# Scale broadcasts read from SBUF, the down matrix's scales taken late on ScalarE and VectorE, the second norm's inverse refined on VectorE

**Profiler page.** The page is one execution under the profiler, slowest core; times in us unless marked ns, Lnnn a source line. Parts: engine busy times, 40 slices in busy tenths (PEclk is TensorE's granted clock), DMA queues, the critical chain, the costliest instruction groups (busy, mean ns, idle before and its releaser), DMA issues.

```text
span 158.3 us, 1867 instructions; the slowest of 8 cores (152.2 to 158.3 us)
## 1 busy us (share of the span) xinstructions
PE 115.2 (73%) x648; PEld 57.6 (36%) x648; DVE 116.8 (74%) x158; ACT 96.9 (61%) x94; POOL 22.5 (14%) x31
## 2 busy tenths in 40 slices
PE   0376767830699790396997699699749999899991
PEld 0464232520673230132433234343323453454540
DVE  0367889930899840845995996899199899999952
ACT  3035986999008129996647729557975986636500
POOL 1200070410069996000000000000000000000000
PEclk9996999996599999659999999999999999999999
DMA  3899999609999999999999999999999999990011
GB/s 113 226 247 334 333 314 321 241 13 198 267 300 315 288 283 276 282 312 240 229 227 222 241 225 247 233 244 242 240 245 245 226 231 207 226 202 28 2 66 66
DMA packets 11689, 35.61 MB, mean 225 GB/s; under 512 B 1568, under 2 KB 2976, under 8 KB 11680
## 3 DMA queue, kind: packets, MB, share of 16 engines
q1 hardware_dynamic: 11392, 35.43, 86.8%
q10 hardware_dynamic: 288, 0.07, 0.4%
HBM read 33.66 MB, written 1.84 MB: 224 GB/s over the span
## 4 chain that ended last, share of the span: by engine, by line
DMA 37%; ACT 17%; PE 13%; DVE 11%; POOL 9%; issue 8%; SPq 4%; DVEq 0%; ACTq 0%; POOLq 0%
DMA raw<-in_packed 20%; PE ps L862 11%; DMA wdq<-in_ctx 9%; ACT nibs L459 7%; DVE wdq L667 7%; ACT nibs L454 4%; DMA s_bc<-s_store 4%; DMA s_store<-s_parts 4%; SPq L326 3%; POOL ln L397 2%; ACT hT L481 2%; POOL late L381 2%; DVE nibs L649 1%; POOL sc L407 1%; PE ps L884 1%
## 5 line engine op out<-in xcount | busy, mean ns | idle before, releaser
L667 DVE TENSOR_TENSOR wdq<-nibs,s_bc 128x2048 f16<-128x2048 int16 (+4 forms) x64 | 75.5, 1231 | 7.3 <-DMA s_bc<-s_store 7.3
L862 PE MATMUL ps<-wdq,xT 128*128 128x512 f16 (+1 forms) x288 | 61.8, 375 | 24.0 <-DVE wdq L667 24.0
L454 ACT ACTIVATE nibs<-raw 128x2048 int16<-128x2048 int32 (+3 forms) x20 | 31.8, 1589 | 33.9 <-DMA raw<-in_packed 27.6
L862 PEld LDWEIGHTS ps<-wdq,xT 128*128 128x128 f16 x288 | 28.3, 103 | 56.3 <-issue 21.7
L459 ACT CAST nibs<-raw 128x2048 int16<-128x2048 int32 (+3 forms) x20 | 31.3, 1563 | 0.0
L862 PE MATMUL ps<-wdq,hT 128*128 128x512 f16 x132 | 29.5, 379 | 0.4 <-DVE wdq L667 0.3
L862 PEld LDWEIGHTS ps<-wdq,hT 128*128 128x128 f16 x132 | 12.6, 98 | 15.2 <-DVE wdq L667 1.4
L691 DVE TENSOR_TENSOR late<-late 128x512 f16<-128x512 f32 (+2 forms) x7 | 3.9, 565 | 11.5 <-ACT late L473 11.5
L649 DVE TENSOR_SCALAR nibs<-nibs 128x2048 int16<-128x2048 int16 (+3 forms) x20 | 11.6, 582 | 0.8 <-ACT nibs L459 0.8
L430 ACT ACTIVATE wdq<-wdq,cst 128x1024 int32<-128x1024 f32 (+1 forms) x9 | 10.1, 1142 | 3.0 <-DMA wdq<-in_ctx 2.9
L810 PE MATMUL ps<-ones 128*128 128x128 f16 x88 | 6.8, 250 | 6.4 <-DMA x<-in_x 6.4
(11 more groups left out here) (79 smaller groups left out, 62.0 us busy)
## 6 DMA issues: line engine op xcount, KB each, us to landing
raw<-in_packed SPq DMA_DIRECT2D x28, 512.0 KB, 12.4
s_bc<-s_store SPq DMA_DIRECT2D x20, 512.0 KB, 15.3
wdq<-in_ctx SPq DMA_DIRECT2D x7, 512.0 KB, 12.6
late<-in_scales SPq DMA_DIRECT2D x2, 512.0 KB, 12.8
s_store<-s_parts SPq DMA_DIRECT2D x2, 512.0 KB, 7.2
raw<-in_packed SPq DMA_DIRECT2D x4, 256.0 KB, 9.7
raw<-in_packed SPq DMA_DIRECT2D x4, 192.0 KB, 13.7
x<-in_x SPq DMA_DIRECT2D x1, 512.0 KB, 5.5
```

The lines of the kernel that those rows point to most:

```text
L454: nc.scalar.activation(nibs[:, u % NIB_SLOTS, 0, 0:flat(u)], src, ACT.Copy, scale=1.0 / 16, bias=-7.5 / 16).then_inc(high_ok, 1)
L667: nc.vector.tensor_tensor(dst, src, by, ALU.mult).then_inc(weighed, 1)
L862: ins = nc.tensor.matmul(ps[:, acc_bank(u), 0:n], turned[:, row, tile + kk, :], w, start=(first and kk == 0), stop=(last and kk == chi - 1))
```

**Old kernel.**

| | before |
|---|---|
| median of 3 runs | 159.61 us |
| the profiled execution's own time | 160.06 us |
| its span (slowest core, core 7) | 158.3 us |
| spans of the 8 cores | 152.2 to 158.3 us |
| VectorE busy | 116.8 us (74%) |
| TensorE busy | 115.2 us (73%) |
| ScalarE busy | 96.9 us (61%) |
| GpSimd busy | 22.5 us (14%) |
| moved by DMA | 35.61 MB, mean 225 GB/s |
| HBM read, written | 33.66 MB, 1.84 MB |

**Reference program.**

```python
def fake_quant(x, scale, zp):
    q = jnp.clip(jnp.round(x / scale + zp), 0., 255.)
    return (q - zp) * scale

def dequant_q40(w, s, out_features, in_features):   # GROUP = 64
    msb = w >> 4
    lsb = (w & 15 ^ 8) - 8
    g = jnp.concatenate([msb, lsb], axis=1).reshape(-1, GROUP)
    return (g * s[:, None]).reshape(out_features, in_features)

# x: (2, 512, 1024), ctx: (2, 1024, 1024); W1, W3: (2752, 1024), W2: (1024, 2752), packed two nibbles to an int32
x = x + matmul(fake_quant(layernorm(x), s1, z1), fake_quant(ctx, s2, z2))
y = layernorm(x)
a = einsum('bsd,hd->bsh', y, W1)
b = einsum('bsd,hd->bsh', y, W3)
x = x + einsum('bsh,dh->bsd', silu(a) * b, W2)
```

**Patch.** The scratch in HBM goes, with its three stores: a unit's broadcast reads its 16 rows from s_parts in SBUF and waits for the splits themselves. The down matrix's scales are loaded after the attention, into aT, which is free then; their greatest value is taken on VectorE after unit 1, the power of two follows in units 1 to 6, and the split is made straight from the loaded values, by ScalarE in unit 7 and VectorE in unit 8. GpSimd no longer has block 2. The four operations that refine the second norm's inverse, and the two that follow, are issued on VectorE after half of unit 1. GpSimd's zeroing of the pads waits for less.

```diff
@@ -64,7 +64,7 @@
 S_BLOCKS = UP_BLOCKS + 1
-SCALE_COLS = S_BLOCKS * NIBS * BANK
+SCALE_COLS = UP_BLOCKS * NIBS * BANK
 S_ROWS = 16
...
@@ -162,8 +162,9 @@
         silu_a = late[:, h_cols + 2 * BANK:h_cols + 4 * BANK].rearrange("p (s n) -> p s n", s=2)
-        s_raw = late[:, 0:SCALE_COLS].rearrange("p (b j n) -> p b j n", b=S_BLOCKS, j=NIBS)
+        s_raw = late[:, 0:SCALE_COLS].rearrange("p (b j n) -> p b j n", b=UP_BLOCKS, j=NIBS)
         xn = late[:, SCALE_COLS:SCALE_COLS + D]
+        s_raw_down = aT[:, :, :, :].rearrange("p i k t -> p (i k t)").bitcast(F32).rearrange("p (j n) -> p j n", j=NIBS)
...
@@ -258,6 +256,9 @@
             return (I2, FACD_LOW)[nib]
+        def s_cells(b):
+            return s_raw[:, b, :, :] if b < UP_BLOCKS else s_raw_down
...
@@ -290,33 +291,29 @@
+            def split_ready(b):
+                sp.wait_ge(s_hi_ok, NIBS * (b + 1))
+                if b == 1:
+                    sp.wait_ge(s_lo_ok, NIBS)
+                else:
+                    sp.wait_ge(s_lo0_ok, NIBS if b == 0 else 2 * NIBS)
             def spread(u):
-                b = scale_slot(u)[1]
-                sp.wait_ge(s_stored[b], 16)
+                quad, b = scale_slot(u)
+                split_ready(b)
                 if u >= S_SLOTS:
...
                     sp.wait_ge(weighed, weighed_to(u - S_SLOTS, 1, 1))
-                quad, b = scale_slot(u)
                 r0 = scale_row(quad, u % 2 if u < UP_UNITS else DOWN[u - UP_UNITS][1])
-                src = s_store[b:b + 1, r0:r0 + S_STEP * (S_ROWS - 1) + 1:S_STEP, :].rearrange("b p n -> p b n")
+                src = s_parts[r0:r0 + S_STEP * (S_ROWS - 1) + 1:S_STEP, b:b + 1, :, :].rearrange("p b j n -> p b (j n)")
                 sp.dma_start(s_bc[:, u % S_SLOTS, :, :].rearrange("p j n -> p (j n)"),
...
-            def store_scales(b):
-                sp.wait_ge(s_hi_ok, NIBS * (b + 1))
-                if b == 0:
-                    sp.wait_ge(s_lo0_ok, NIBS)
-                else:
-                    sp.wait_ge(s_lo_ok, NIBS * b)
-                rows = slice(0, scale_rows(b))
-                sp.dma_start(s_store[b, rows, :], s_parts[rows, b, :, :].rearrange("p j n -> p (j n)")
-                             ).then_inc(s_stored[b], 16)
             def load_scales(b, rows):
-                sp.dma_start(s_raw[0:rows, b, :, :], scales[0:rows, b, :, :]).then_inc(scales_in[b], 16)
+                sp.dma_start(s_cells(b)[0:rows, :, :], scales[0:rows, b, :, :]).then_inc(scales_in[b], 16)
...
@@ -324,21 +321,18 @@
                 sp.dma_start(ctx_land[:, t, c0:c1], ctx_rows[:, t, c0:c1]).then_inc(ctx_in_s[i], 16)
-            load_scales(UP_BLOCKS, P)
             load_unit(0)
...
             load_unit(RAW_SLOTS - 1)
-            store_scales(0)
             for u in range(RAW_SLOTS):
...
                 spread(u)
-                if u == RAW_SLOTS + 1:
-                    store_scales(1)
-                if u == RAW_SLOTS + 3:
-                    store_scales(UP_BLOCKS)
                 if u == RAW_SLOTS:
+                    sp.wait_ge(attn_done, 2)
+                    load_scales(UP_BLOCKS, P)
                     sp.dma_start(ident16[:, :], ident16_in).then_inc(ident16_in_s, 16)
...
@@ -373,50 +367,37 @@
-                pool.wait_ge(fac_ok, 1 if b < UP_BLOCKS else 2)
+                pool.wait_ge(fac_ok, 1)
                 pool.wait_ge(smax_ok, b + 1)
...
                     factor = sc[rows, scale_factor(b, nib):scale_factor(b, nib) + 1]
-                    nc.gpsimd.tensor_tensor(s_raw[rows, b, nib, :], s_raw[rows, b, nib, :],
+                    nc.gpsimd.tensor_tensor(s_cells(b)[rows, nib, :], s_cells(b)[rows, nib, :],
                                             factor.to_broadcast([scale_rows(b), BANK]), ALU.mult).then_inc(s_scaled, 1)
...
                 rows = slice(0, scale_rows(b))
-                pool.wait_ge(s_scaled, NIBS * b)
+                pool.wait_ge(s_scaled, NIBS)
                 for nib in range(NIBS):
                     pool.wait_ge(s_hi_ok, NIBS * b + nib + 1)
-                    nc.gpsimd.tensor_tensor(s_parts[rows, b, nib, BANK:2 * BANK], s_raw[rows, b, nib, :],
+                    nc.gpsimd.tensor_tensor(s_parts[rows, b, nib, BANK:2 * BANK], s_cells(b)[rows, nib, :],
                                             s_parts[rows, b, nib, 0:BANK].bitcast(BF16), ALU.subtract).then_inc(s_lo_ok, 1)
...
-            pool.wait_ge(rstd_ok, 1)
-            link(nc.gpsimd.tensor_tensor(l(TMP), l(RSTD), l(VAR), ALU.mult))
-            link(nc.gpsimd.tensor_tensor(l(TMP), l(TMP), l(RSTD), ALU.mult))
-            link(nc.gpsimd.tensor_scalar(l(TMP), l(TMP), -0.5, 1.5, ALU.mult, ALU.add))
-            link(nc.gpsimd.tensor_tensor(l(RSTD), l(RSTD), l(TMP), ALU.mult))
-            nc.gpsimd.tensor_tensor(l(SAR), l(RSTD), k(SA), ALU.mult).then_inc(inner_ok, 1)
-            nc.gpsimd.tensor_tensor(l(SHR), l(RSTD), k(SH), ALU.mult).then_inc(inner_ok, 1)
+            pool.wait_ge(x_turned, 2)
+            pool.wait_ge(s_hi_ok, NIBS * UP_BLOCKS)
+            pool.wait_ge(s_lo0_ok, NIBS)
+            pool.wait_ge(s_lo_ok, NIBS)
+            nc.gpsimd.memset(h_rows[:, :, 1, 0:GROUP], 0.0).then_inc(pads_ok, 1)
+            nc.gpsimd.memset(h_rows[:, :, 1, H_PAIRS * GROUP - GROUP:], 0.0).then_inc(pads_ok, 1)
             pool.wait_ge(sc_ok, 2)
-            nc.gpsimd.tensor_scalar(k(FACD_LOW), k(I2), 2.0 ** -LOW_SHIFT, None, ALU.mult).then_inc(fac_ok, 1)
             link(nc.gpsimd.tensor_tensor(k(SO), k(G1), k(G3), ALU.mult))
...
                                     ALU.mult).then_inc(outer_ok, 1)
-            scale(UP_BLOCKS)
-            scales_lo(UP_BLOCKS)
-            pool.wait_ge(x_turned, 2)
-            pool.wait_ge(s_hi_ok, NIBS * S_BLOCKS)
-            pool.wait_ge(s_lo0_ok, NIBS)
-            pool.wait_ge(s_lo_ok, NIBS * (S_BLOCKS - 1))
-            pool.wait_ge(resid, 2)
-            nc.gpsimd.memset(h_rows[:, :, 1, 0:GROUP], 0.0).then_inc(pads_ok, 1)
-            nc.gpsimd.memset(h_rows[:, :, 1, H_PAIRS * GROUP - GROUP:], 0.0).then_inc(pads_ok, 1)
         @block.scalar
...
@@ -434,15 +415,15 @@
                 for nib in range(NIBS):
-                    act.wait_ge(s_scaled, NIBS * (b - 1) + nib + 1)
-                    nc.scalar.copy(s_parts[rows, b, nib, 0:BANK].bitcast(BF16), s_raw[rows, b, nib, :]).then_inc(s_hi_ok, 1)
-            def first_scales_hi(nib):
-                act.wait_ge(fac_ok, 1)
-                act.wait_ge(scales_in[0], 16)
-                nc.scalar.activation(s_parts[:, 0, nib, 0:BANK].bitcast(BF16), s_raw[:, 0, nib, :], ACT.Copy,
-                                     scale=k(scale_factor(0, nib))).then_inc(s_hi_ok, 1)
+                    act.wait_ge(s_scaled, nib + 1)
+                    nc.scalar.copy(s_parts[rows, b, nib, 0:BANK].bitcast(BF16), s_cells(b)[rows, nib, :]).then_inc(s_hi_ok, 1)
+            def direct_scales_hi(b, nib):
+                act.wait_ge(fac_ok, 1 if b == 0 else 2)
+                act.wait_ge(scales_in[b], 16)
+                nc.scalar.activation(s_parts[:, b, nib, 0:BANK].bitcast(BF16), s_cells(b)[:, nib, :], ACT.Copy,
+                                     scale=k(scale_factor(b, nib))).then_inc(s_hi_ok, 1)
...
@@ -520,8 +501,9 @@
                     take_apart(u + NIB_LEAD)
-                if u == 0:
-                    scales_hi(2)
+                if u == 7:
+                    for nib in range(NIBS):
+                        direct_scales_hi(UP_BLOCKS, nib)
                 if u == 2:
...
@@ -560,9 +542,9 @@
-            def inverse_std():
-                dve.wait_ge(std_ok, 1)
+            def inverse_std(n):
+                dve.wait_ge(std_ok, n + 1)
                 link(nc.vector.reciprocal(l(RSTD), l(STD)))
...
@@ -587,15 +569,15 @@
                 dve.wait_ge(scales_in[j], 16)
-                nc.vector.tensor_reduce(smax[rows, j:j + 1], s_raw[rows, j, :, :], AX.XY, ALU.max,
+                nc.vector.tensor_reduce(smax[rows, j:j + 1], s_cells(j)[rows, :, :], AX.XY, ALU.max,
                                         apply_absolute_value=True).then_inc(smax_ok, 1)
-            def first_scales_lo(nib):
-                dve.wait_ge(fac_ok, 1)
-                dve.wait_ge(s_hi_ok, nib + 1)
-                nc.vector.scalar_tensor_tensor(s_parts[:, 0, nib, BANK:2 * BANK], s_raw[:, 0, nib, :],
-                                               k(scale_factor(0, nib)), s_parts[:, 0, nib, 0:BANK].bitcast(BF16),
+            def direct_scales_lo(b, nib):
+                dve.wait_ge(fac_ok, 1 if b == 0 else 2)
+                dve.wait_ge(s_hi_ok, NIBS * b + nib + 1)
+                nc.vector.scalar_tensor_tensor(s_parts[:, b, nib, BANK:2 * BANK], s_cells(b)[:, nib, :],
+                                               k(scale_factor(b, nib)), s_parts[:, b, nib, 0:BANK].bitcast(BF16),
                                                ALU.mult, ALU.subtract).then_inc(s_lo0_ok, 1)
...
@@ -724,13 +706,12 @@
                 if i in (6, 7):
```

(40 more changed lines are left out.)

**Outcome.** The kernel now needs 3.7% less time.

The changed kernel took 153.53 us (median of 4 executions, 152.92 to 153.99), the kernel before 159.57 us beside it: 0.9632 of the time, 95% interval 0.9581 to 0.9683. Measured again in a later series it was 0.9666 (0.9611 to 0.9721).

What follows compares the result with a forecast made beforehand. The prediction took a relay of transfers (store, then broadcast) to bound the kernel first, and DMA from 73 us on. It summed 159.6 - 6.3 - 3 = 150.3 us and predicted 150 us, range 143 to 157.

Steps and rivals of the forecast that it cites:

- The stretch ahead of the first multiplication is a relay: Before the first multiplication: store 6.34 us, then first broadcast 6.74 us; without the store, start about 6.3 us earlier.
- A gain has to reach the long stage as an earlier stream of transfers: From 73 us on DMA is the limit, 232 GB/s at share 1.04; the 6.3 us reaches it.
- GpSimd's relay for the inverse and the down scales leaves the path: Between 33.4 and 73 us: GpSimd's steps (3.85 us, 2.91 us and neighbours) leave the path, counted as 3 us gained.
- The working of that term: From 33.4 to 73 us: 10.4 MB less 0.75 MB at 286 GB/s, 34 us instead of 40, half counted.
- The late load of the down scales may stall VectorE a little: Down scales loaded late may stall VectorE a little; their work adds about 2 us where DMA is the limit.
- The broadcasts may run faster or slower from SBUF: In the long stage: broadcasts, a third of the bytes, may change speed either way when read from SBUF.
- the 6 us more that a faster read would bring: In the long stage: faster SBUF reads move the rate toward VectorE's pace, some 6 us more gained.
- the slower kernel: Over 12 units: slower SBUF reads stretch the period from 6.5 to 7.5 us, costing 12 us, ending at 162 us.

**Why the prediction was right, and which of its terms missed.**

The prediction was 150 us, with a range from 143 to 157 us; measured were 153.53 us, 6.0 us under before. The main cause of the gain is that the relay through the scratch in HBM is gone: the store of the first scales (6.34 us) and the read that could start only when it had landed held back the whole queue of loads behind them, and the three stores put 1.31 MB on it. Three kernels isolate it. The kernel before, with its stores and waits but broadcasts read from SBUF, took 0.9985 of the time before (0.9932 to 1.0038). The same kernel without the stores and the waits for them took 0.9599 (0.9454 to 0.9743). The changed kernel, with broadcasts of the same size read from HBM but no store ahead of them, took 0.9537 (0.9440 to 0.9633), and the changed kernel itself beside it 0.9666. What counts is that nothing has to be stored and waited for, and not where the rows lie. How much of it is the wait and how much the stores' bytes no run parts. Counted in bytes, the loads that the gap had held back (0.9 MB) and the two later stores (0.8 MB) are about half each.

Point by point:

- The stretch ahead of the first multiplication is a relay, and without the store all starts about 6.3 us earlier: right as to the start. The first multiplication came 6.8 us earlier on the mean of the cores (38.2 to 31.4 us). But the start is not what the gain is made of: with the store alone gone the first multiplication came 3.9 us earlier, and the end 6.9 us. In transfers the earlier start was smaller than 6.3 us: by 40.2 us the mean core was 0.9 MB of loads ahead, some 3.7 us at 241 GB/s. That the total came near is in part luck, as the two later stores, 3.3 us by the same rate, were counted at only some 1.3 us.
- A gain has to reach the long stage as an earlier stream of transfers, since DMA is the limit there: right. With the scale broadcasts of the last 15 of the 20 units left out the kernel took 146.5 and 147.25 us, with VectorE busy 32.89 of 34 us and a DMA share of 0.37 late in it. At 40.2 us the mean core had 24.0 MB left to move instead of 25.7; the 1.7 MB are 7 us at 241 GB/s (an estimate), and the mean span fell by 7.3 us. The rate itself did not carry it: from 48 to 118 us the mean core moved 262 GB/s before and 265 after, 256 in a second profile. The slowest core, which is the metric, gained 6.0.
- GpSimd's relay for the inverse and the down scales leaves the path, and with the later stores gone that brings 3 us more: this is the term that missed. GpSimd's part measured nothing that can be told from zero. The kernel before with only the broadcasts from SBUF and no store, in which GpSimd's operations stayed whole and ScalarE still waited 6.4 us for them, took 0.9599 (0.9454 to 0.9743), as fast as the full change (0.9632). The two intervals together leave room for up to 2 us, as an estimate, and not for 3. The step that failed was to count idle time of VectorE (5.66 us busy of 15.80) as time to be won in a stretch whose DMA share was already 1.01. The engines could only reach the same loads sooner.
- The working of that term shows the same. From 33.4 to 73 us it set 34 us against 40, at 286 GB/s, and took half. Of those 6 us, 3.3 are the slow stretch up to 40.2 us (146 GB/s) brought up to 286 GB/s, a stretch of the same gap in the stream as the 6.3 us counted before it, and 2.6 are the bytes of the two later stores, read as 0.75 MB (they are 0.79 MB). GpSimd's operations, which began at 44.98 us, are in neither part. And 286 GB/s was not reached: over those 39.6 us the mean core moved 274 GB/s before and 274 GB/s after. What sets that rate no run shows.
- The late load of the down scales may stall VectorE a little: it stalls it by 7.5 us, which is not a little, and yet at no cost that shows clearly. With this wait taken away VectorE worked 7.33 us in the same stretch instead of 0.01, the queues moved 289 instead of 287 GB/s on the slowest core, and two executions took 152.99 and 151.85 us, the changed kernel 153.53 us. That it costs no more than 1 to 2 us rests on those two, and on the mean span of 147.9 us in both beside 147.8 to 148.9.
- The broadcasts may run faster or slower from SBUF: neither, in the kernel's time. With only the source changed the kernel before took 0.9985 of its time (0.9932 to 1.0038). So both the 6 us more that a faster read would bring and the slower kernel (each row read eight times out of SBUF, 162 us) are refuted at this shape: 4 KB a row, 16 rows.

The Trainium skill, DMA: Bandwidth & Descriptors, section "Anatomy of one DMA", puts a DMA at about 2 us of fixed cost, most of it the receipt of the last write, which it calls slowest where the target is HBM, plus the bytes at 436 GB/s. The fit is given for the path through GpSimd; by it the 512 KB of the store would be 3.2 us as an estimate, and this trace has 6.34 us, with other loads still in the queues. By that section the semaphore that a reader waits for fires only when the last byte is confirmed in the target memory; the trace agrees, as the broadcasts were issued at 33.41 us, when the store issued at 27.05 us had landed.

The Trainium skill, HBM Reference, section "Specifications (TRN2)", gives each of two cores that share a memory about 358 GB/s. Here the long stage ran at some 260 GB/s per core, and 10.5 MB less read from HBM per core left the time as it was (0.9985), so that share does not look like the limit of this kernel's long stage.

**What to carry to other kernels.**

Where one queue feeds a stream that is the limit later, count the bytes that are still to be moved at the end of a gap. A relay that holds the queue back is worth the loads that it kept from being moved, plus those of its bytes that fall into the full stream, at the later rate (here 0.9 and 0.8 MB at 241 GB/s), whichever engine seems to wait; its length in the chain (6.34 us) is not that number. An engine's wait in the chain was worth nothing that shows where the DMA share beside it was already 1. A new stall of 7.5 us on an engine behind a full stream cost no more than 1 to 2 us; it may well turn up as soon as the stream gets shorter, which no run here tests by itself.

**What the runs showed of the hardware.**

- Broadcasts of 16 rows of 4 KB, each to 8 partitions, cost the kernel the same time from SBUF and from HBM (0.9985, 0.9932 to 1.0038, with only the source changed). The rates are less sharp: from 48 to 118 us the mean core moved 256 and 265 GB/s in two profiles of the changed kernel and 258 with broadcasts from HBM, and in the kernel before 262 from HBM and 276 from SBUF.
- With all 8 cores at it and DMA shares of 0.97 to 1.03, the cores of one execution differ: from 48 to 118 us of the changed kernel they moved between 247 and 281 GB/s, and their spans ran from 143.7 to 152.2 us. The core with the lowest rate had the longest span.
- A DMA share of 1.0 to 1.05 stood beside rates from 222 to 318 GB/s in stretches of 6 us of the kernel before. The share says that the queues had work, and not what rate they reach; what sets the rate stays open.
